# A plain fp32 up product for the third layer's experts, in place of three products of rounded halves

### What is the reference?

```python
def _L2_ffn_ref(x, w12, w3, gate_w):
    scores = jnp.einsum('btd,ed->bte', x, gate_w)
    topk_scores, topk_idx = jax.lax.top_k(scores, TOP_K)
    topk_probs = jax.nn.softmax(topk_scores, axis=-1)
    total_probs = jnp.sum(jax.nn.one_hot(topk_idx, E, dtype=topk_probs.dtype) * topk_probs[..., None], axis=-2)
    h12 = jnp.einsum('btd,ehd->bteh', x, w12)          # 128 -> 512, per expert
    h1, h2 = (h12[..., :H], h12[..., H:])              # H = 256
    hidden = jax.nn.silu(h1) * h2
    expert_out = jnp.einsum('bteh,edh->bted', hidden, w3)
    y = jnp.sum(total_probs[..., None] * expert_out, axis=-2)
    return y
```

### Which lines change?

For `flip=True` the weights are kept in fp32, the tokens are read as they are (`cols_in`), and one plain fp32 product takes the place of the three fp32r products. The split of the tokens, the low part of the weights and the semaphores for both are gone. Transposes, copies of the weights, down products and everything with `flip=False` are as before.

```diff
-        up = [st.sb(f"up{k}", [C, 2 * IN], F32R if flip else F32) for k in range(2)]
+        up = [st.sb(f"up{k}", [C, 2 * IN]) for k in range(2)]
...
-            up_low = [st.sb(f"up_low{k}", [C, 2 * IN], F32R) for k in range(2)]
-            x_high = st.sb("x_high", [C, TOKENS], F32R)
-            x_low = st.sb("x_low", [C, TOKENS], F32R)
...
-                at_least(pe, up_split, at(i, k, 1))
...
-                    pe.wait_ge(up_split, at(i, k, 1, 1))
...
-                            parts = ([(up[k], x_high), (up_low[k], x_high), (up[k], x_low)] if flip
-                                     else [(up[k], cols_in)])
-                            for m, (w, x) in enumerate(parts):
-                                last = nc.tensor.matmul(pair_ps[:, n % 2, g, :], w[:, w_cols], x[:, cols],
-                                                        start=m == 0, stop=m == len(parts) - 1)
+                            last = nc.tensor.matmul(pair_ps[:, n % 2, g, :], up[k][:, w_cols], cols_in[:, cols],
+                                                    start=True, stop=True)
...
-                pe.wait_ge(x_split, CHUNKS)
...
-                for c in range(CHUNKS):
-                    cols = slice(c * HALF, (c + 1) * HALF)
-                    nc.scalar.activation(x_high[:, cols], cols_in[:, cols], ACT.Copy).then_inc(x_rounded, 1)
...
-            def low_weights(i, k):
-                dve.wait_ge(w_ready, at(i, k, 2, 1))
-                nc.vector.tensor_tensor(up_low[k][:, :], flip_ps[:, 0, :], up[k][:, :].bitcast(F32),
-                                        ALU.subtract).then_inc(up_split, 1)
...
-                    if flip and c == TURN_AT + 1 and following(i, k):
-                        low_weights(*following(i, k))
...
-                    dve.wait_ge(x_rounded, c + 1)
-                    nc.vector.tensor_tensor(x_low[:, cols], cols_in[:, cols], x_high[:, cols].bitcast(F32),
-                                            ALU.subtract).then_inc(x_split, 1)
-                low_weights(0, 0)
```

More of the change, by code:

```diff
@@ L1905, in experts_stage @@
         rows_done, rows_added, mine_ready = st.sem("rows_done"), st.sem("rows_added"), st.sem("mine_ready")
-        x_rounded, x_split, up_split = st.sem("x_rounded"), st.sem("x_split"), st.sem("up_split")
         n_w = 2 if flip else 3
@@ L2094, in step @@
                         my_share(i, k)
-            if flip:
-                for c in range(CHUNKS):
-                    cols = slice(c * HALF, (c + 1) * HALF)
-                    dve.wait_ge(x_rounded, c + 1)
-                    nc.vector.tensor_tensor(x_low[:, cols], cols_in[:, cols], x_high[:, cols].bitcast(F32),
-                                            ALU.subtract).then_inc(x_split, 1)
-                low_weights(0, 0)
             experts(dve, lambda i: [step(i, k) for k in pair])
```

### What does the profiler show before the change?

The page is one execution under the profiler, slowest core; times in us unless marked ns, Lnnn a source line. Parts: engine busy times, 40 slices in busy tenths (PEclk is TensorE's granted clock), DMA queues, the critical chain, the costliest instruction groups (busy, mean ns, idle before and its releaser), DMA issues. The chain is left out here.

```text
span 3587.1 us, 48335 instructions
## 1 busy us (share of the span) xinstructions
PE 3118.0 (87%) x14997; PEld 1764.4 (49%) x14997; DVE 1824.6 (51%) x4001; ACT 1239.1 (35%) x1974; POOL 1104.5 (31%) x686
## 2 busy tenths in 40 slices
PE   5999999999758997462899994969999999999797
PEld 3344444444336665361455553855555555555444
DVE  4455555555426654323565645555666666666311
ACT  1233333333206664120333431314444444444331
POOL 2000000000014443223466661015555555555400
PEclk6576666666657768695899996979999999999898
DMA  4000000000031001271000000000000000000100
GB/s 133 18 24 18 19 22 18 18 24 18 7 105 40 27 24 40 64 216 46 4 1 2 2 1 15 23 13 3 2 2 1 2 1 2 1 2 1 34 0 12
DMA packets 83610, 90.11 MB, mean 25 GB/s; under 512 B 21069, under 2 KB 64407, under 8 KB 83527
## 3 DMA queue, kind: packets, MB, share of 16 engines
q1 hardware_dynamic: 67478, 66.83, 6.3%
q0 software_dynamic: 4528, 10.70, 1.1%
q10 hardware_dynamic: 11520, 11.54, 1.0%
HBM read 63.22 MB, written 25.17 MB: 25 GB/s over the span
## 5 line engine op out<-in xcount | busy, mean ns | idle before, releaser
L960 DVE TENSOR_REDUCE L_attn_part_max<-L_attn_work 128x1 f32<-128x512 f32 x1280 | 874.0, 691 | 490.9 <-PE L_attn_work L721 486.2
L906 ACT ACTIVATE L_attn_probs<-L_attn_scores 128x1024 f32<-128x1024 f32 x640 | 655.2, 1024 | 1217.5 <-PE L_attn_scores L741 621.0
L680 POOL TENSOR_TENSOR L_attn_prob_sum<-L_attn_prob_sum,L_attn_probs 128x1024 f32<-128x1024 f32 x288 | 683.7, 2374 | 267.2 <-ACT L_attn_probs L906 263.1
L738 PE MATMUL L_attn_scores<-L_attn_queries,L_attn_keys 128*128 128x512 f32 (+1 forms) x1280 | 657.1, 527 | 8.4 <-DMA L_attn_queries_b<-L_attn_max_rows 5.8
L758 PE MATMUL L_attn_outs<-L_attn_probs,L_attn_values 128*32 128x256 f32 (+1 forms) x3584 | 639.2, 564 | 0.0
L738 PEld LDWEIGHTS L_attn_scores<-L_attn_queries,L_attn_keys 128*128 128x128 f32 (+1 forms) x1280 | 263.9, 213 | 259.6 <-issue 165.9
L721 PE MATMUL L_attn_work<-L_attn_keys,L_attn_queries 128*128 128x512 f32 x768 | 347.1, 455 | 39.4 <-DVE L_attn_queries L954 26.7
L205 POOL MEMSET L_norm_power<- 128x16 f32 x8 | 0.9, 114 | 1187.6 <-POOLq L80 1175.7
L721 PE MATMUL L_attn_work<-L_attn_keys_m,L_attn_queries_m 64*128 64x512 f32 x512 | 339.8, 669 | 16.1 <-DVE L_attn_queries L998 10.2
L741 PE MATMUL L_attn_scores<-L_attn_queries_b,L_attn_keys_b 65*128 65x512 f32 x768 | 306.8, 399 | 0.0
L721 PEld LDWEIGHTS L_attn_work<-L_attn_keys,L_attn_queries 128*128 128x128 f32 x768 | 147.4, 192 | 292.4 <-DVE L_attn_part_max L960 202.0
(11 more groups left out here) (284 smaller groups left out, 3747.7 us busy)
## 6 DMA issues: line engine op xcount, KB each, us to landing
L_attn_keys<-L_stack_k SPq DMA_DIRECT2D x64, 128.0 KB, 2.4
L_attn_queries<-L_stack_q SPq DMA_DIRECT2D x64, 128.0 KB, 2.5
L_experts_up<-L_ffn_routed_gate_w SPq DMA_DIRECT2D x48, 128.0 KB, 2.2
L_experts_up<-L_ffn_routed_up_w SPq DMA_DIRECT2D x48, 128.0 KB, 2.4
L_experts_down<-L_ffn_routed_down_w SPq DMA_DIRECT2D x48, 128.0 KB, 2.5
L_stack_q<-L_qkv_qh SPq DMA_DIRECT2D x16, 256.0 KB, 5.1
L_stack_q<-L_qkv_ql ACTq DMA_DIRECT2D x16, 256.0 KB, 5.1
L_attn_keys_m<-L_stack_k SPq DMA_DIRECT2D x32, 128.0 KB, 2.4
```

What stands on the lines that cost most here:

```text
L680: nc.gpsimd.tensor_tensor(prob_sum[b][:, :], probs[:, 0, :] if k == 1 else prob_sum[b][:, :], probs[:, k, :], ALU.add).then_inc(probs_adde ...
L738: last = nc.tensor.matmul(scores[:, bank, cols], keys[b][:, k * P:(k + 1) * P], queries[b][:, cols], start=True, stop=small)
L906: nc.scalar.activation(probs[:, k, :], scores[:, k % 2, :], ACT.Exp, scale=scale).then_inc(exp_done, 1)
L960: nc.vector.tensor_reduce(part_max[:, k // 2, k % 2:k % 2 + 1], work[:, bank, :], AX.X, ALU.max).then_inc(work_drained, 1)
```

### How long did it take before?

| | us |
|---|---|
| time before, median of 3 | 3582.82 |
| lowest and highest of the 3 | 3581.93, 3587.52 |
| span of the profiled execution | 3587.1 |
| TensorE busy with matmuls in it | 3118.0 (87%) |
| VectorE busy | 1824.6 (51%) |
| ScalarE busy | 1239.1 (35%) |
| mean granted TensorE clock | 0.821 of full speed |

### What was predicted before the run?

The prediction took TensorE to bound the third layer's experts: 0.70 us more per chunk, 22.4 us over 32 chunks, about 0.5 us given back at the start and perhaps lost again, so 3582.8 + 22 = 3605 us, range 3599 to 3611 us.

### Faster or slower?

Run time went up by 0.83%.

The changed kernel takes 3607.51 us (median of 5, 3596.55 to 3611.41) against 3581.93 us for the kernel before (median of 5 timed beside it, 3570.38 to 3587.52). The ratio is 1.0083 with a 95% interval of 1.0059 to 1.0107: slower by 21 to 38 us of 3582. The two medians themselves lie 25.6 us apart. The profiled execution took 3607.51 us; its span is 3605.9 us, 18.8 more than the 3587.1 us of before.

The account below looks back on a forecast made before the run.

Parts of the forecast that it names:

- The main cause: Third layer's experts: TensorE sets the pace; a chunk goes from 4.52 to 5.22 us, 22.4 us over 32 chunks.
- the work taken from VectorE and ScalarE is worth nothing in the loop: Third layer's experts: low parts and rounding taken from VectorE and ScalarE gain nothing except at the stage's start.
- a matmul record's length is not a product's price: Shared expert's plain fp32 chunk: eight records for four products, so one product counts as two records and costs 0.86 us.
- a price of that length: Rival, long run of experts: a plain product costs about 0.60 us against 0.68; 10 us less, 3572 us; faster 0.03.
- 0.5 us is given back at the start, and the low clock may take it again: First expert's start: no wait for low weights, TensorE about 0.5 us sooner; first products at low clock may cost as much.
- The sum of 22 us on 3582.8, 3605 us, with 3599 to 3611 us as the range: Whole kernel: 22.4 us from 32 chunks, the start's gain and low clock's cost give 22 us; slower by over 0.2%: 0.94.

### Why was the prediction right in direction and mechanism, and where its size failed?

**The main cause.** The change makes the kernel slower because TensorE bounds the third layer's experts, and there a plain fp32 product of 128x512 costs it 0.86 us, where the three fp32r products that it replaces cost 0.68. The fp32r price stands in two rows of the kernel before (start and length in us first). They are third products of the same chunk, three sums apart, so one sum of three products takes (2252.10 - 2250.05) / 3 = 0.68 us:

```profile
2250.05 0.39 PE L2001 MATMUL L_experts_pair_ps<-L_experts_x_low,L_experts_up 128*128 128x512 f32 x1
...
2252.10 0.39 PE L2001 MATMUL L_experts_pair_ps<-L_experts_x_low,L_experts_up 128*128 128x512 f32 x1
```

A chunk of 512 tokens went from 4.52 to 5.22 us; 32 chunks are 22 us, and the stage, counted from the first transpose of weights to the start of the last down products, measured 173.7 us against 151.7. Making every plain product twice raised it by 109.6 us, 0.856 us per product, which gives the price directly. The Trainium skill, page "FP8 and Floating Point Precision", section "TensorE Precision Notes", says that true fp32 takes four passes through the array. The trace comes near that in price, as 0.857 us is the time of 3.8 single fp32r products (0.68 / 3 = 0.227 us each). It shows two records for one product, so a count of passes is not seen here.

**That the work taken from VectorE and ScalarE is worth nothing in the loop.** Right. With the plain product and all the splitting work still done, the loop behind the first expert's start took 161.20 us, against 161.21 without that work. With three fp32r products and VectorE's low parts left out it took 140.36 us, against 140.39 before.

**That a matmul record's length is not a product's price.** Right, and it decided the direction: a plain product leaves two records of 0.592 us each that overlap, and at a price of that length the kernel would have become faster. The start of one product to the start of the next is what counts.

**That 0.5 us is given back at the start, and the low clock may take it again.** The first product came 2.50 us after the first transpose instead of 3.05, so 0.55 us were given back; the two times from which the prediction took "about 0.5" are 0.60 us apart. From there to the last down products the stage took 171.2 instead of 148.7 us, 22.6 more, against 22.4 from the chunks. What the low clock costs at the start varies by itself: in two executions of the changed kernel the stage differed by 1.65 us, nearly all of it there. It grew by 22.0 us in one and by 20.4 in the other, so that the first hits the forecast to the tenth is luck.

**The sum of 22 us on 3582.8, 3605 us, with 3599 to 3611 us as the range.** This step failed. It holds no term for the time outside the stage, which puts the difference there at zero without a reason, and its range leaves 6 us on either side, little more than the 5.6 us by which three times of the kernel before lay apart. The first timing measured a ratio of 1.0083, 29.7 us on 3582, and by it 3582.8 becomes 3612.6 us, over the range. With 22.0 us in the stage this leaves 7.7 us for the outside (3.6 us by the two medians, 3607.5 and 3581.9). The runs showed scatter in place of the zero: a further 26 executions of the kernel before lay between 3559.5 and 3602.8 us, 43 us apart, and the same changed kernel timed again gave a ratio of 1.0044 (1.0023 to 1.0065), 16 us, on the other side of 22. All 17 executions of the changed kernel average 20.1 us more than all 31 of the kernel before, near what the stage grew by.

**Where the scatter comes from.** In six traces (one of the kernel before, two of the changed kernel, three of variants of the stage) the code outside the stage took 3423.0 to 3435.4 us. The part that varies most is the second layer's windowed attention, with the same matmuls each time: 401.5 us at a mean granted clock of 0.72, 396.4 at 0.73, 392.1 at 0.75, 384.4 at 0.77. It runs before the changed stage, so the change cannot act on it by its order of work. The changed kernel's outside was 3432.2 and 3424.7 us in two executions, not longer than the 3435.4 us of the one traced execution before, so no lasting loss elsewhere was seen.

The two timings of the changed kernel differ in the same way. The five executions of the first averaged 3606.46 us at a granted clock of 0.8268, the twelve of the second 3598.55 us at 0.8292, while the kernel before averaged 3580.6 and 3580.8 us beside them. Among the 26 later executions of the kernel before, a straight line through time and clock falls by 2.8 us for each 0.001 of clock. By that estimate 6.6 of the 7.9 us between the two timings go with the clock. Why the five ran at a lower clock, and in which stage, stays open, as only one of them was traced.

### What carries over to other kernels?

Price a matmul from start to start in a stretch where TensorE does not wait, and count how many records one product leaves: here a plain fp32 product leaves two records of 0.59 us and costs 0.86. Splitting an fp32 product into three fp32r products costs TensorE 20% less than one plain fp32 product (0.68 against 0.86 us, at 128x512 and the full granted clock), so where TensorE is the bound and the other engines have room for the split, the "simpler" product is the slower one. Where a long stage runs at a granted clock that moves, the scatter of the whole kernel has to be in the range of a forecast, and a few times of one session are too few to show it: three lay within 5.6 us here, 26 within 43.

### What did the runs show of the hardware that was not expected?

The granted clock of one and the same stretch of code, the second layer's windowed attention, differed between executions on a single core by 0.05 of full speed (0.72 to 0.77 over some 390 us), and the time of the stretch by 17 us. In finer windows of the kernel before (window, length, then busy time and count of TensorE, its weight loads, VectorE, ScalarE and GpSimd, granted clock, DMA share, GB/s) it changes between the two levels within that stretch, and one of the windows in which TensorE is busy throughout lies at the lower level:

```profile
1206.00:1216.00 10.00, 8.38 (x91) 5.83 (x86) 7.92 (x16) 7.35 (x24) 4.75 (x6) 0.89 0.08 27
1216.00:1226.00 10.00, 10.00 (x63) 7.02 (x63) 5.62 (x11) 5.33 (x18) 4.40 (x5) 0.50 0.09 26
...
1326.00:1336.00 10.00, 8.02 (x94) 5.62 (x88) 7.41 (x16) 8.20 (x27) 4.79 (x7) 1.00 0.17 52
```

From 1216 to 1226 TensorE is busy for all of 10 us at 0.50 (1.2 GHz) and makes 63 matmuls; from 1326 to 1336 it is busy for 8.02 us at 1.00 (2.4 GHz) and makes 94. Part of the full busy time is the low clock itself, at which each matmul lasts longer: 480 transposes in that stretch last 328 ns on average in the run at 0.77 and 345 ns in the one at 0.72. In the 10 us in which the clock fell, from 1206 to 1216 (0.89 on average), TensorE was busy for 8.38 us. What makes the clock fall there was not tried.
